# A chain of attention and expert layers on one core: the sixteen-head attention turned from four calls per layer into one stream of eight sequences, and another order of issue in the hyperbolic attention

## The edit

The sixteen-head attention of a layer becomes one block for all eight sequences. In turn k TensorE makes the scores for the maxima of sequence k, the turned scores and the weighted values of sequence k - 1, the projections of k + 1 and the output of k - 2, step by step in the order in which they are written. The scores use two pairs of banks (0 to 3), the turned scores one pair (4 and 5), the weighted values bank 6 alone, and everything else shares bank 7 in turns (`take_bank7`). The projections are made one sequence at a time, 256 columns each. The maxima of a sequence are turned and added to the queries in place at the end of its turn, and the norms of a pair follow at the end of VectorE's turn. In the hyperbolic attention the operations stay the same, and the three loops of TensorE, ScalarE and VectorE have another order.

```diff
-        def heads_stage(p, a=0):
-
-            X, Y = pair(XALL, p), pair(YALL, p)
+        def heads_stage():
+
+            count = NPAIR * NSEQ
+            steps = H // 2
+            queries = [ROWS[:, r, :, 0:SEQ] for r in range(3)]
+            keys = [ROWS[:, r, :, SEQ:TOK] for r in range(3)]
+            CTX = scr(4 * CAUSAL + NT * G * P + 2 * NT * VROW + P + TOK, TOK)
+            spread = MN.rearrange("p t g (j r) -> p t (g j) r", j=J)
...
+            def half(k, tensor):
+
+                return tensor[:, k % 2 * SEQ:k % 2 * SEQ + SEQ]
...
+                    bank7_read = []
+
+                    def take_bank7(signal, value):
+
+                        if bank7_read:
+                            pe.wait_ge(*bank7_read[-1])
+                        bank7_read.append((signal, value))
+
...
+                    def project(k, g):
+
+                        if not exists(k):
+                            return
+                        take_bank7(f_k, 4 * k + g + 1)
+                        pe.wait_ge(ht_ready, k + 1)
+                        for i in range(2):
+                            last = mm(bank(7, i * SEQ, i * SEQ + SEQ), w(["f_wq", "f_wk"][i], g * P, P), half(k, HT), start=(i == 0), stop=True, skip_group_check=True)
                         last.then_inc(f_proj, 1)
...
+                    def values(k):
+
+                        if not exists(k):
+                            return
...
+                    def scores(k, j):
+
+                        if not exists(k):
+                            return
+                        n = steps * k + j
+                        pe.wait_ge(f_q, 4 * k + j // 2 + 1)
+                        pe.wait_ge(f_k, 4 * k + j // 2 + 1)
+                        if n >= 2:
+                            pe.wait_ge(f_max, n - 1)
+                        first = 2 * (n % 2)
+                        for i in range(2):
+                            for hh in range(2):
+                                h = 2 * j + hh
+                                g, r = h // J, slice(32 * (h % J), 32 * (h % J) + 32)
+                                mm(bank(first + hh, i * P, i * P + (i + 1) * P), queries[k % 3][r, g, i * P:i * P + P],
+                                   keys[k % 3][r, g, 0:(i + 1) * P], start=(i == 0), stop=False, skip_group_check=True)
+                        for hh in range(2):
+                            last = mm(diagonals(first + hh), ident_bf[:], both_tiles(up_bf), start=False, stop=True, skip_group_check=True)
+                        last.then_inc(f_s, 1)
...
+                    def turn_maxima(k, r):
+
+                        if not exists(k):
+                            return
+                        take_bank7(f_qb, 4 * k + 2 * r + 2)
+                        pe.wait_ge(f_neg, k + 1)
+                        for g in (2 * r, 2 * r + 1):
                             for i in range(2):
...
+                                o = bank(7, g % 2 * SEQ + i * P, g % 2 * SEQ + i * P + P)
+                                last = nc.tensor.transpose(o, MN[:, 2 * (k % 2) + i, g, :], ident)
+                        last.then_inc(f_mt, 1)
+
+                    def turned_scores(k, j):
+
+                        if not exists(k):
+                            return
+                        n = steps * k + j
+                        pe.wait_ge(f_qb, 4 * k + j // 2 + 1)
+                        if n:
+                            pe.wait_ge(f_p, n)
+                        for i in range(2):
                             for hh in range(2):
...
+                                h = 2 * j + hh
+                                g, r = h // J, slice(32 * (h % J), 32 * (h % J) + 32)
+                                mm(bank(4 + hh, i * SEQ, SEQ + i * P), keys[k % 3][r, g, i * P:i * P + P],
+                                   queries[k % 3][r, g, i * P:SEQ], start=(i == 0), stop=False, skip_group_check=True)
+                        for hh in range(2):
+                            last = mm(diagonals(4 + hh), ident_bf[:], both_tiles(low_bf), start=False, stop=True, skip_group_check=True)
+                        last.then_inc(f_st, 1)
+
...
+                    def pv(k, j):
+
+                        if not exists(k):
+                            return
+                        n = steps * k + j
+                        pe.wait_ge(f_p, n + 1)
+                        if j == 0:
+                            pe.wait_ge(f_v, k + 1)
+                            pe.wait_ge(f_rows, 1)
+                            if k:
+                                pe.wait_ge(f_ctx, 2 * k)
+                        weigh_values(j, k % 2, 6, f_V, f_ones, [f_PT[n % 2][:, hh, :] for hh in range(2)]).then_inc(f_pv, 1)
...
+                    def output(k):
+
+                        if not exists(k):
+                            return
+                        take_bank7(x_out, k + 1)
+                        pe.wait_ge(f_ctx, 2 * k + 2)
+                        for t in range(2):
+                            last = mm(bank(7, t * D, t * D + D), half(k, CTX)[:, t * P:t * P + P], w("f_wo"), start=True, stop=True)
...
+                    for k in range(-2, count + 2):
+                        scores(k, 0)
+                        turned_scores(k - 1, 0)
+                        turn_normed(k + 1)
+                        values(k)
+                        scores(k, 1)
+                        turned_scores(k - 1, 1)
+                        pv(k - 1, 0)
+                        project(k + 1, 0)
+                        scores(k, 2)
+                        turned_scores(k - 1, 2)
+                        pv(k - 1, 1)
+                        project(k + 1, 1)
+                        scores(k, 3)
+                        turned_scores(k - 1, 3)
+                        pv(k - 1, 2)
+                        project(k + 1, 2)
+                        scores(k, 4)
+                        turned_scores(k - 1, 4)
+                        pv(k - 1, 3)
+                        project(k + 1, 3)
+                        scores(k, 5)
+                        turned_scores(k - 1, 5)
+                        pv(k - 1, 4)
+                        scores(k, 6)
+                        turned_scores(k - 1, 6)
+                        pv(k - 1, 5)
+                        output(k - 2)
+                        scores(k, 7)
+                        turned_scores(k - 1, 7)
+                        pv(k - 1, 6)
+                        pv(k - 1, 7)
+                        turn_maxima(k, 0)
+                        turn_maxima(k, 1)
 
...
+                    nc.scalar.preload_act_table_set("natural_log_exp_and_others")
...
+                    def take_normed(k):
+
+                        if not exists(k):
+                            return
+                        act.wait_ge(ht_psum, k + 1)
+                        if k >= 2:
+                            act.wait_ge(f_vp, k - 1)
+                            act.wait_ge(f_proj, 4 * k - 4)
+                        A(half(k, HT), bank(7, 0, SEQ), ACT.Identity, scale=w("f_ln", 0, 1), bias=w("f_ln", 1, 1)).then_inc(ht_ready, 1)
...
+                    def high(k, g):
+
+                        if not exists(k):
+                            return
+                        n = 4 * k + g
+                        act.wait_ge(f_proj, n + 1)
+                        if n >= 2:
+                            act.wait_ge(f_k, n - 1)
+                        for i in range(2):
+                            A(HIGH[:, n % 2, i * SEQ:i * SEQ + SEQ], bank(7, i * SEQ, i * SEQ + SEQ), ACT.Identity,
+                              bias=w("f_ones") if i else 0.0).then_inc(f_high, 1)
+
+                    def weights(k, j):
+
+                        if not exists(k):
+                            return
+                        n = steps * k + j
+                        act.wait_ge(f_st, n + 1)
+                        if n >= 2:
+                            act.wait_ge(f_pv, n - 1)
+                        A(f_PT[n % 2], PS[:, 4:6, 0:CAUSAL], ACT.Exp, scale=SCALE_F).then_inc(f_p, 1)
...
+                    def denominators(k):
+
+                        if not exists(k):
+                            return
+                        act.wait_ge(f_pv, steps * k + steps)
+                        if k >= 2:
+                            act.wait_ge(f_ctx, 2 * k - 2)
+                        den = half(k, f_den)
+                        for i in range(2):
+                            rows_out, rows_den = slice(i * HALF, i * HALF + HALF), slice(HALF - i * HALF, P - i * HALF)
+                            A(den[rows_out, :], bank(6)[rows_den, i * SEQ:i * SEQ + SEQ], ACT.Ln).then_inc(f_logden, 1)
+                        act.wait_ge(f_logden, 2 * k + 2)
...
+                    for k in range(-2, count + 2):
+                        take_normed(k + 1)
+                        weights(k - 1, 0)
+                        denominators(k - 2)
+                        high(k + 1, 0)
```

(181 more changed lines are left out.)

189 lines of the change are left out of this document (38 added, 151 removed).

## The program it belongs to

```python
def _L1_ffn_ref(x, ln1_scale, ln1_shift, wq, wk, wv, wo, bo, ln2_scale, ln2_shift, gate_w, w1, w2, w3):
    ...
    def attention(x, wq, wk, wv, wo, bo):          # 16 heads of 8 features
        b, t, _ = x.shape
        q = (x @ wq).reshape(b, t, HEADS, HEAD_DIM)
        k = (x @ wk).reshape(b, t, HEADS, HEAD_DIM)
        v = (x @ wv).reshape(b, t, HEADS, HEAD_DIM)
        scores = jnp.einsum('bqhd,bkhd->bhqk', q, k)
        mask = jnp.arange(t)[:, None] < jnp.arange(t)[None, :]
        scores = jnp.where(mask, -jnp.inf, scores)
        attn = jax.nn.softmax(scores / np.sqrt(HEAD_DIM), axis=-1)
        ctx = jnp.einsum('bhqk,bkhd->bqhd', attn, v).reshape(b, t, EMB)
        return ctx @ wo + bo
    ...
    h = layernorm(x, ln1_scale, ln1_shift)
    x = x + attention(h, wq, wk, wv, wo, bo)
    h = layernorm(x, ln2_scale, ln2_shift)
    x = x + moe_ff(h, gate_w, w1, w2, w3)
    return x
...
    x = x + _L1_attn_a_ref(_layernorm(x, axis=-1), ...)      # the recurrence
    x = x + _L1_ffn_ref(_layernorm(x, axis=-1), ...)         # heads_stage, experts(2)
    x = x + _L1_attn_b_ref(_layernorm(x, axis=-1), ...)      # hyperbolic_stage
    x = x + _L1_ffn_ref(_layernorm(x, axis=-1), ...)         # heads_stage, experts(3)
```

## The kernel as it stood

| | |
|---|---|
| time, median of 3 runs | 2437.3 us (2427.49 to 2442.5) |
| the profiled execution: its own time, its span | 2438.56 us, 2436.5 us |
| TensorE matmul, VectorE, ScalarE, GpSimd busy | 81%, 64%, 43%, 17% of the span |
| mean granted clock of TensorE over the span | 0.818 |
| the first four sixteen-head blocks | 909 to 1221 us |
| inside the first of them: norms begin, first projection, first scores, first turned scores, end | 910.80, 922.54, 934.62, 954.12, 986.5 us |
| the hyperbolic attention | 1420 to 1928 us |

### Profiler output for the unedited kernel

How to read it: one execution, slowest core, us unless ns; L and a number is a source line. 1 busy time by engine, 2 the same in 40 slices (tenths; PEclk the granted TensorE clock), 3 DMA queues, 4 the chain that set the end, 5 groups by cost and what they waited for, 6 DMA issues and landing times. The chain is left out here.

```text
span 2436.5 us, 28536 instructions
## 1 busy us (share of the span) xinstructions
PE 1984.7 (81%) x10200; PEld 1154.2 (47%) x10200; DVE 1554.6 (64%) x2818; ACT 1054.1 (43%) x1553; POOL 414.8 (17%) x346
## 2 busy tenths in 40 slices
PE   5799985999967748777989977788787688777999
PEld 4566654566623434334555533344444344334565
DVE  4466554666559875543456659999999645543665
ACT  3344323343322302232334358998988323233343
POOL 1222211122226511111022210000000101110222
PEclk9799987999967876676779987876866578677999
DMA  4000000000010000000000000000000000000000
GB/s 160 0 1 1 1 1 1 1 1 1 1 52 0 0 0 1 1 1 1 1 0 1 1 0 1 1 1 1 1 1 1 1 1 1 1 1 1 5 5 9
DMA packets 5083, 15.73 MB, mean 6 GB/s; under 512 B 208, under 2 KB 4304, under 8 KB 4432
## 3 DMA queue, kind: packets, MB, share of 16 engines
q1 hardware_dynamic: 4944, 13.91, 1.5%
HBM read 12.86 MB, written 1.05 MB: 6 GB/s over the span
## 5 line engine op out<-in xcount | busy, mean ns | idle before, releaser
L916 ACT ACTIVATE SCR<-PS 128x512 f32<-128x512 f32 x320 | 190.9, 597 | 482.1 <-PE PS L815 481.9
L1004 DVE TENSOR_TENSOR SCR<-SCR,PS 128x512 f32<-128x512 f32 (+1 forms) x296 | 203.0, 686 | 279.6 <-ACT SCR L916 266.1
L813 PE MATMUL PS<-ROWS 128*128 128x512 f32 (+1 forms) x640 | 367.0, 573 | 3.3 <-DVE SCR L1007 3.3
L833 PE MATMUL PS<-SCR,W 128*128 128x512 f32 (+1 forms) x640 | 342.5, 618 | 1.6 <-DVE SCR L1007 1.6
L1063 POOL TENSOR_TENSOR ROWS<-W,ROWS 128x704 fp32r<-128x704 f32 (+1 forms) x128 | 192.2, 1502 | 606.0 <-ACT ROWS L882 606.0
L489 POOL TENSOR_TENSOR rstd<-var,minus_half 128x2 f32<-128x2 f32 x96 | 69.1, 748 | 1256.0 <-DVE var L472 1256.0
L815 PE MATMUL PS<-ROWS 128*128 128x512 f32 (+1 forms) x640 | 258.5, 404 | 0.0
L814 PE MATMUL PS<-ROWS 128*128 128x512 f32 (+1 forms) x640 | 257.5, 402 | 0.0
L1007 DVE TENSOR_TENSOR SCR<-SCR,PS 128x512 f32<-128x512 f32 x320 | 219.5, 686 | 52.2 <-ACT SCR L916 42.0
L1207 ACT ACTIVATE SCR<-PS 128x768 f32<-128x768 f32 x128 | 103.7, 810 | 266.8 <-PE PS L1156 266.8
L501 PE MATMUL PS<-SCR 128*32 128x256 f32 (+1 forms) x3072 | 199.2, 386 | 7.0 <-DVE YALL L1718 6.0
(11 more groups left out here) (275 smaller groups left out, 3511.6 us busy)
## 6 DMA issues: line engine op xcount, KB each, us to landing
W<-in_w SPq DMA_DIRECT2D x1, 4418.0 KB, 15.0
W<-in_w SPq DMA_DIRECT2D x1, 3072.0 KB, 9.9
W<-in_w SPq DMA_DIRECT2D x1, 2106.0 KB, 19.7
W<-in_w SPq DMA_DIRECT2D x1, 1484.0 KB, 22.7
XALL<-in_x SPq DMA_DIRECT2D x4, 256.0 KB, 4.7
out<-XALL SPq DMA_DIRECT2D x4, 256.0 KB, 2.3
W<-in_w SPq DMA_DIRECT2D x1, 456.0 KB, 3.6
```

The costliest lines, as they stand in the source:

```text
L813: mm(o, m_whi[ge % 2][:, a:a + m], m_hthi_t[p % 2], start=True, stop=False)
L833: mm(bank(5), w(pre + "_down", u * D, D, rows=m), m_hid[0:m, g % 3, :], start=(u == 0), stop=(u == nu - 1)).then_inc(m_down, 1)
L916: A(m_sg[0:m, g % 3, :], PS[0:m, 1 + g % 2, :], ACT.Silu).then_inc(m_silu, 1)
L1004: then(TT(gate, gate, PS[0:m, 6 + e % 2, :], ALU.mult))
```

## On the chip

Slower: a run takes 1.4% more time than it did.

The changed kernel takes 2473.71 us (median of 4, 2472.41 to 2475.45), beside 2439.9 us for the kernel before on the same occasions: the ratio is 1.0144, with a 95% interval of 1.0101 to 1.0188. That is slower by 34 us, the direction that was forecast, but less than half of the 78 us that the prediction gave.

A forecast was written before the change was run, and what follows sets the result against it. The prediction took TensorE's turns with their waits to set the sixteen-head layers, and VectorE the hyperbolic stage. Seven turns (280) plus 72 made 352 us per layer, 80 more for both: 2515 us, 2430 to 2590 8 times in 10.

The forecast's parts named there:

- The sign: Whole kernel: slower than before, chance 0.72; faster 0.15, same 0.13.
- the plain order of the stream: Sixteen-head blocks: the order adds waits for exponentials, projection halves, turned maxima, normalisation and norms; a layer takes 40 us more.
- the hyperbolic stage "about the same": Hyperbolic attention: still bound by VectorE, 113.0 of 118.5 us per pair, so about the same time in the new loops.
- seven full turns per layer, at 40 us each: Sixteen-head stream: a turn takes 35 us at full clock, 50 with half-speed matmuls, so 40; seven make 280.
- fill and drain: Beginning and end of each layer's sixteen-head stream: about 72 us beside the seven full turns, 352 us per layer.
- The wait inside a step: Projection's end to next turned scores: about 2.0 us against 0.75 of scores, 1.2 us lost in four or five steps.
- The norms were put at 6 us of wait per pair: End of VectorE's turn in the sixteen-head stream: the norms cost about 6 us per pair, exposed.
- The clock was put near 0.75: Sixteen-head stream: with gaps in every step, TensorE's granted clock is near 0.75, as in the hyperbolic stretch.

## Review

### Why the prediction missed the size and had the direction

**The sign, and why it is what it is.** The forecast was 2515 us, 78 more than before: 40 us more in each of the two sixteen-head layers, nothing in the hyperbolic stage. The prediction said that the plain order of the stream would put waits of its own in the place of the blocks' serial ends. That held in kind. The stream alone made the kernel 47.1 us slower, and the new hyperbolic order alone made it 14.1 us faster; the whole change cost 34 us (2473.7 against 2439.9 us). The main cause is the order inside the stream, not the stream: TensorE waited 38.7 us in the two layers for exponentials that ScalarE made only after it had taken a projection, and 45.6 for norms, 29.4 of it inside the layers where other work could have covered it. With the exponential put ahead of the projection, nothing else changed, the kernel took 2439.0 us and its loss was gone, though the two layers were still 12 us longer than before and only the hyperbolic order made up for them. With the norms moved between the maxima, and nothing else, it took 2422.9. With both it took 2401.6 us, 40 us faster than the kernel before; 14 of the 40 are the hyperbolic order's, which leaves about 26 for the stream, an estimate.

Waits are only one part of how the order acts. Of the 47.1 us by which the two layers grew, TensorE's idle time makes 16.8 and its busy time 30.4, and the busy part stood mostly in the projections, whose records went from 72.0 to 104.0 us. Moving the norms took 20.2 us of idle time and 38.1 us of busy time away, with a granted clock of 0.82 in place of 0.71 and 0.79. That the order costs and gives back this time is shown by the two edits; why the clock moved as it did is not.

**The step that failed, first: the hyperbolic stage "about the same".** It was judged by VectorE's busy time, 113.0 of 118.5 us per pair, and the conclusion was that a stage bound by that engine takes about the same time in another order. The rest was 5.5 us per pair, and the new order removed about half: the period fell from 117.9 to 115.2 us while VectorE's work stayed at 112.4 to 112.8, and the kernel with this part alone was 14.1 us faster (ratio 0.9944). The term was put at 0 and was -14.

**Second, and larger: seven full turns per layer, at 40 us each.** The sum was seven turns of 40 us and 72 us of fill and drain, 352 us a layer. Read from the outputs of successive sequences, the four turns in the middle took 39.3 us on average in the first layer and 37.5 in the second. But only six turns are full. The seventh, that of the last sequence, has no projections and no norms behind it and took 30.3 and 30.9 us. If all six full turns took what those four did, fill and drain are what is left of 341.4 and 323.5 us, 75.1 and 67.6, so 72 was right on average. Counting the seventh turn as full cost 9.4 us per layer and the turns another 6 x 1.6 = 9.6, 38 us for both layers. These lines of the changed kernel's timeline (the sum of each output, sequences 0 to 5 in the first layer) give the turns as differences of their starts:

```profile
1033.08 0.42 DVE L1418 TENSOR_TENSOR YALL<-PS,YALL 128x256 f32<-128x256 f32 x1 [1.10 <-PE PS L1201]
1076.85 0.42 DVE L1418 TENSOR_TENSOR YALL<-PS,YALL 128x256 f32<-128x256 f32 x1 [1.11 <-PE PS L1201]
1108.64 0.42 DVE L1418 TENSOR_TENSOR YALL<-PS,YALL 128x256 f32<-128x256 f32 x1 [1.10 <-PE PS L1201]
1154.50 0.42 DVE L1418 TENSOR_TENSOR YALL<-PS,YALL 128x256 f32<-128x256 f32 x1 [1.10 <-PE PS L1201]
1190.45 0.42 DVE L1418 TENSOR_TENSOR YALL<-PS,YALL 128x256 f32<-128x256 f32 x1 [1.10 <-PE PS L1201]
1220.70 0.42 DVE L1418 TENSOR_TENSOR YALL<-PS,YALL 128x256 f32<-128x256 f32 x1 [2.73 <-PE PS L1201]
```

The differences of 43.8 and 45.9 us hold the norms of a pair, those of 31.8 and 36.0 do not; 30.3 is the seventh turn.

**The wait inside a step was too large.** From the end of a projection to the next turned scores the prediction put 2.0 us, of which 0.75 are covered by scores, so 1.2 us lost in four or five steps of a turn. The gap was 1.71 us (1066.43 to 1068.14), and TensorE stood idle for 0.89 of it. At the lower level the gap was again 1.70 us (1054.21 to 1055.91), but the slower scores covered more of it and only 0.37 were lost. The two levels together gave 38.7 us in 53 waits.

**What held, and what held by luck.** With a projection at the 0.86 us that its columns took before, the prediction's terms make a step of 4.4 us at the full clock (2.0 from the projection's end to the turned scores, 0.71, 0.8 and 0.86); it took 4.24 (1088.67 to 1092.91). At the half clock the same sum with that level's durations (2.0, 1.15, 1.44 and 1.7) gives 6.3, and it took 6.30 (1052.20 to 1058.50). Both are near by luck: the gap was 0.3 us shorter than put, and the projection 0.2 to 0.3 us longer. The norms were put at 6 us of wait per pair and took 4.2 to 5.2. The clock was put near 0.75, and was 0.71 in the first layer and 0.79 in the second. With the seventh turn at 30.6 us and the six others at 38.4 the sum is 333 us a layer; against the 617.8 us that both layers really took before (the prediction had 312 for each), that is 48 more, and 34 with the hyperbolic part at -14.

**The clock.** Both layers run the same program on the same number of matmuls, and one took 341.4 us and the other 323.5, at 0.71 and 0.79; in the kernel with the same stream and the old hyperbolic order it was 331.0 and 344.0, at 0.74 and 0.71. Each layer of the changed kernel began at 0.50, with 8.2 and 8.1 us in which TensorE stood idle for the norms: the first 50 us were at that level, as its windows show for both layers.

```profile
911.50:962.00 50.50, 32.25 (x102) 18.17 (x102) 25.94 (x71) 8.41 (x19) 8.29 (x12) 0.50 0.00 0
...
1947.70:1999.10 51.40, 33.13 (x107) 18.79 (x108) 26.84 (x79) 8.41 (x19) 8.28 (x12) 0.50 0.00 1
```

"TensorE: Matmul & The Clock Gate" of the Trainium skill says in its part 1, on the clock gate, that the default state is throttled and that activity releases it. The start of both layers agrees, with 0.50 for 50.5 and 51.4 us in which TensorE was busy 32 to 33 us. The kernel with the norms moved agrees too: 29.4 us of waits for norms went, and the clock was 0.82 in both layers. The kernel with the exponential put first does not bear this out: 36.7 us of idle time went, and the clocks were 0.74 and 0.72 in place of 0.71 and 0.79; over the whole kernel the clock was 0.817 to 0.821 in its ten runs, against 0.820 to 0.825 in the four of the changed kernel. Which gaps the gate answers to remains open here.

### What to carry to other kernels

Whether a stream of overlapping turns gained over serial blocks was decided here by each engine's own order: two edits that moved no work to another engine, one in ScalarE's list and one in VectorE's, turned 34 us lost into 40 us won, with the 14 us of the hyperbolic order in both. In each list, look for an operation whose input comes late standing ahead of one whose output another engine waits for through a single buffer. When a stream's time is summed in turns, price the first and the last turns by what they contain, and where the bounding engine is busy 95%, still list its waits before an order of issue is called neutral. Before a difference in one stage of one profile is explained, look at how much that stage moves between profiles in which nothing of it was changed.

### What the hardware showed that was not expected

The time of a stage can move with TensorE's granted clock though its program is the same: the stream's two layers took 323.5 to 344.0 us in four readings, at 0.79 to 0.71. Three gaps of 4.2 to 5.2 us in each layer were worth 51 us, with 29 us of waits in them, and the clock rose in both layers. The gaps of up to 1.0 us, 53 in both layers, were worth 35 us, with 39 us of waits in them; how much each layer got of it these profiles cannot tell. A matmul of fp32 over 512 columns can be cut into two of 256 with no loss when they stand together (9.79 against 9.76 us for the eight projections of a pair), while the same four records cost about 0.2 us more when they stood alone between other matmuls.
